# Cross-attention and quantised FFN on one core: another order of the score halves in the regular attention tiles

## The diff under test

In regular tiles the order of the eight halves becomes (0,0) (0,1) (1,0) (1,1) (2,0) (3,0) (2,1) (3,1), on all engines; the counts that engines wait for follow it. TensorE's o_proj of block 3 now stands before the scores of (2,1), and x_T of part 3 behind them. VectorE's inv_sum of (3,0) is no longer behind neg_max of (3,1) and the last ln1_stats.

```diff
+HALVES = [(0, 0), (0, 1), (1, 0), (1, 1), (2, 0), (3, 0), (2, 1), (3, 1)]
 # ScalarE, regular tiles
-                    if k in (0, SUBS - 1):
-                        x_lead(t + 1, k)
-                    exps(t, k, 0)
-                    if 0 < k < SUBS - 1:
-                        x_lead(t + 1, k)
-                    exps(t, k, 1)
...
+                    exps(t, 2, 0)
+                    x_lead(t + 1, 2)
+                    exps(t, 3, 0)
+                    exps(t, 2, 1)
+                    x_lead(t + 1, 3)
+                    exps(t, 3, 1)
 # VectorE, regular tiles
-                for k in range(0 if begins(t) else SUBS):
-                    neg_max(t, k, 0)
-                    if k:
-                        inv_sum(t, k - 1, 1)
-                    if k == SUBS - 1:
-                        x_trail(t + 1, k)
-                    x1(t - 1, 1 - par, k)
-                    if k >= 2:
-                        w_max(t, 0, [k - 2])
-                    neg_max(t, k, 1)
-                    if k < SUBS - 1:
-                        x_trail(t + 1, k)
-                    if nth2 is not None:
-                        ln1_stats(t + 2, par, nth2, k)
-                    inv_sum(t, k, 0)
-                if not begins(t):
-                    w_max(t, 1, [0, 1])
-                    inv_sum(t, SUBS - 1, 1)
...
+                neg_max(t, 2, 0)
+                inv_sum(t, 1, 1)
+                x1(t - 1, 1 - par, 2)
+                neg_max(t, 3, 0)
+                x_trail(t + 1, 2)
+                later_stats(2)
+                inv_sum(t, 2, 0)
+                x1(t - 1, 1 - par, 3)
+                neg_max(t, 2, 1)
+                w_max(t, 0, [0, 1])
+                inv_sum(t, 3, 0)
+                neg_max(t, 3, 1)
+                x_trail(t + 1, 3)
+                inv_sum(t, 2, 1)
+                later_stats(3)
+                w_max(t, 1, [0, 1])
+                inv_sum(t, 3, 1)
 # TensorE, scores: what a half waits for
-                    after(pe, "exps", t, 2 * (k - 1) + 1)
+                    after(pe, "exps", t, nth_half(t, k - 1, 1))
...
 # TensorE, regular tiles
-                    scores(t, par, k, 0)
-
-                    if k in (0, SUBS - 1):
-                        x_T(t + 1, 1 - par, k)
-                    if k == 0:
-                        scores(t, par, k, 1)
-                    o_proj(t - 1, k)
-                    if 0 < k < SUBS - 1:
-                        x_T(t + 1, 1 - par, k)
-                    if k:
-                        scores(t, par, k, 1)
...
+                    scores(t, par, 2, 0)
+                    o_proj(t - 1, 2)
+                    x_T(t + 1, ahead, 2)
+                    scores(t, par, 3, 0)
+                    o_proj(t - 1, 3)
+                    scores(t, par, 2, 1)
+                    x_T(t + 1, ahead, 3)
+                    scores(t, par, 3, 1)
```

More of the change, by code:

```diff
@@ L302, in nth_half @@
         def nth_half(t, k, hf):
-            return SUBS * hf + k if by_octets(t) else 2 * k + hf
+            return SUBS * hf + k if by_octets(t) else HALVES.index((k, hf))
         def halves(t):
-            return [(k, hf) for hf in range(2) for k in range(SUBS)] if by_octets(t) else \
-                [(k, hf) for k in range(SUBS) for hf in range(2)]
+            return [(k, hf) for hf in range(2) for k in range(SUBS)] if by_octets(t) else HALVES
         def x_bank(t, k):
@@ L745, in tile @@
             def tile(t, par, first):
-                for k in range(SUBS):
-                    if first:
+                if first:
+                    for k in range(SUBS):
                         x_lead(t + 1, k)
                         exps(t, k, 1)
-                        continue
-                    if k in (0, SUBS - 1):
-                        x_lead(t + 1, k)
-                    exps(t, k, 0)
-                    if 0 < k < SUBS - 1:
-                        x_lead(t + 1, k)
-                    exps(t, k, 1)
+                else:
+                    x_lead(t + 1, 0)
+                    exps(t, 0, 0)
+                    exps(t, 0, 1)
+                    exps(t, 1, 0)
+                    x_lead(t + 1, 1)
+                    exps(t, 1, 1)
+                    exps(t, 2, 0)
[4 more added lines that the diff above has]
+                    exps(t, 3, 1)
                 for s in SECOND_HALF:
@@ L1117, in first_half, with regular_half, later_stats @@
                     inv_sum(0, k, 1)
+            def regular_half(t, par, nth2):
+                def later_stats(k):
+                    if nth2 is not None:
+                        ln1_stats(t + 2, par, nth2, k)
+                neg_max(t, 0, 0)
+                x1(t - 1, 1 - par, 0)
+                neg_max(t, 0, 1)
+                x_trail(t + 1, 0)
+                later_stats(0)
+                inv_sum(t, 0, 0)
+                neg_max(t, 1, 0)
+                inv_sum(t, 0, 1)
+                x1(t - 1, 1 - par, 1)
+                neg_max(t, 1, 1)
+                x_trail(t + 1, 1)
+                later_stats(1)
+                inv_sum(t, 1, 0)
+                neg_max(t, 2, 0)
[15 more added lines that the diff above has]
+                inv_sum(t, 3, 1)
             def tile(t, par, nth2, first):
@@ L1121, in tile @@
                     first_half()
-                for k in range(0 if begins(t) else SUBS):
-                    neg_max(t, k, 0)
-                    if k:
-                        inv_sum(t, k - 1, 1)
-                    if k == SUBS - 1:
-                        x_trail(t + 1, k)
-                    x1(t - 1, 1 - par, k)
-                    if k >= 2:
-                        w_max(t, 0, [k - 2])
-                    neg_max(t, k, 1)
-                    if k < SUBS - 1:
-                        x_trail(t + 1, k)
-                    if nth2 is not None:
-                        ln1_stats(t + 2, par, nth2, k)
-                    inv_sum(t, k, 0)
-                if not begins(t):
-                    w_max(t, 1, [0, 1])
-                    inv_sum(t, SUBS - 1, 1)
+                else:
+                    regular_half(t, par, nth2)
                     w_inv(t, 0)
@@ L1500, in x_T @@
                 elif k == KT - 1 and not (isinstance(t, int) and t == 1):
-                    after(pe, "exps", t - 1, 2 * (SUBS - 2))
+                    after(pe, "exps", t - 1, HALVES.index((SUBS - 2, 0)))
                 elif k:
@@ L1547, in scores @@
                 elif hf and k:
-                    after(pe, "exps", t, 2 * (k - 1) + 1)
+                    after(pe, "exps", t, nth_half(t, k - 1, 1))
                 elif k >= 2:
-                    after(pe, "exps", t, 2 * (k - 2))
+                    after(pe, "exps", t, nth_half(t, k - 2, 0))
                 elif k:
@@ L1585, in p_T @@
                 else:
-                    after(pe, "exps", t, 2 * (SUBS - 2))
+                    after(pe, "exps", t, nth_half(t, SUBS - 2, 0))
                     if n == 0:
@@ L1708, in tile @@
                     first_half()
-                for k in range(0 if begins(t) else SUBS):
-                    scores(t, par, k, 0)
-                    if k in (0, SUBS - 1):
-                        x_T(t + 1, 1 - par, k)
-                    if k == 0:
-                        scores(t, par, k, 1)
-                    o_proj(t - 1, k)
-                    if 0 < k < SUBS - 1:
-                        x_T(t + 1, 1 - par, k)
-                    if k:
-                        scores(t, par, k, 1)
+                else:
+                    ahead = 1 - par
+                    scores(t, par, 0, 0)
+                    x_T(t + 1, ahead, 0)
+                    scores(t, par, 0, 1)
+                    o_proj(t - 1, 0)
+                    scores(t, par, 1, 0)
+                    o_proj(t - 1, 1)
+                    x_T(t + 1, ahead, 1)
+                    scores(t, par, 1, 1)
+                    scores(t, par, 2, 0)
[6 more added lines that the diff above has]
+                    scores(t, par, 3, 1)
                 for s in SECOND_HALF:
```

## The program it belongs to

```python
x = x + xattn(layernorm(x), ctx, ctx, ...)     # x: 2 x 2048 x 512, ctx: 2 x 77 x 512
x = x + ffn(layernorm(x), ...)                 # int8 values, inner width 1408
def xattn(q, k, v, ...):
    qh, kh, vh = heads(q @ Wq.T + bq), heads(k @ Wk.T + bk), heads(v @ Wv.T + bv)
    attn = softmax(einsum('bhqd,bhkd->bhqk', qh, kh) * 32 ** -0.5)
    return einsum('bhqk,bhkd->bhqd', attn, vh).merge_heads() @ Wo.T + bo
```

## Where the time went without the edit

| what | value |
|---|---|
| median of 3 runs | 630.26 us |
| profiled execution, its own time | 626.86 us |
| span of its trace | 625.1 us |
| PE busy | 588.0 us (94%) |
| DVE busy | 505.5 us (81%) |
| ACT busy | 392.0 us (63%) |
| POOL busy | 249.1 us (40%) |
| mean granted TensorE clock | 0.996 |

### Its profile

The page is one execution under the profiler, slowest core; times in us unless marked ns, Lnnn a source line. Parts: engine busy times, 40 slices in busy tenths (PEclk is TensorE's granted clock), DMA queues, the critical chain, the costliest instruction groups (busy, mean ns, idle before and its releaser), DMA issues. The chain is left out here.

```text
span 625.1 us, 11177 instructions
## 1 busy us (share of the span) xinstructions
PE 588.0 (94%) x3568; PEld 362.9 (58%) x3568; DVE 505.5 (81%) x1042; ACT 392.0 (63%) x1095; POOL 249.1 (40%) x296
## 2 busy tenths in 40 slices
PE   7999799989989999999998998999999999998996
PEld 4757476677776766767766655444444444443442
DVE  6989298698695895986965896999999988886986
ACT  2584495786777867967868746455554453699600
POOL 4247958659578587586635740000000000000110
PEclk9999899999999999999999999999999999999999
DMA  8804303522533335117137215331223144289757
GB/s 297 322 2 139 101 2 136 149 95 107 124 135 87 85 134 135 49 52 195 68 118 202 90 24 175 101 97 38 86 84 101 34 138 189 78 327 245 128 93 183
DMA packets 50800, 77.27 MB, mean 124 GB/s; under 512 B 35251, under 2 KB 36275, under 8 KB 45504
## 3 DMA queue, kind: packets, MB, share of 16 engines
q1 hardware_dynamic: 49536, 69.09, 34.1%
q0 software_dynamic: 1216, 7.61, 6.5%
HBM read 45.83 MB, written 22.55 MB: 109 GB/s over the span
## 5 line engine op out<-in xcount | busy, mean ns | idle before, releaser
L1823 PE MATMUL ps<-xqT,wguT 128*128 128x512 bf16 x680 | 148.1, 379 | 0.8 <-DVE x1in L1373 0.6
L714 ACT ACTIVATE pr<-ps,nmx 128x77 f32<-128x77 f32 x512 | 135.7, 378 | 14.4 <-DVE nmx L1023 13.8
L1823 PEld LDWEIGHTS ps<-xqT,wguT 128*128 128x128 bf16 x680 | 65.6, 98 | 82.9 <-DVE hs L1373 4.5
L871 ACT ACTIVATE sg<-ps,sgu_x 128x512 f32<-128x512 f32 x88 | 60.3, 687 | 75.6 <-PE ps L1823 71.7
L1626 PE MATMUL ps<-wo,oT 128*128 128x512 f32 x384 | 98.9, 403 | 2.3 <-DVE oT L1052 1.2
L655 POOL DMA_DIRECT2D out<-x1in x7 | 6.5, 923 | 229.5 <-DVE x1in L1437 229.5
L1527 PE MATMUL ps<-xT,wq 128*128 128x512 f32 x384 | 96.0, 399 | 1.4 <-DVE oT L1013 1.1
L1527 PEld LDWEIGHTS ps<-xT,wq 128*128 128x128 f32 x384 | 69.7, 188 | 22.2 <-issue 5.9
L1626 PEld LDWEIGHTS ps<-wo,oT 128*128 128x128 f32 x384 | 69.0, 188 | 20.2 <-issue 3.2
L579 POOL TENSOR_TENSOR pr<-pr,inv 128x512 f32<-128x512 f32 x64 | 67.4, 1053 | 5.0
L1861 PE MATMUL ps<-wdT,wguT 128*128 128x512 bf16 x308 | 67.2, 379 | 1.8 <-DVE wguT L1426 1.7
(11 more groups left out here) (142 smaller groups left out, 895.7 us busy)
## 6 DMA issues: line engine op xcount, KB each, us to landing
res<-x SPq DMA_DIRECT2D x8, 1024.0 KB, 5.4
out<-res SPq DMA_DIRECT2D x8, 1024.0 KB, 4.4
x1in<-out SPq DMA_DIRECT2D x8, 1024.0 KB, 5.1
xin<-x SPq DMA_DIRECT2D x7, 1024.0 KB, 6.5
out<-x1in POOLq DMA_DIRECT2D x7, 1024.0 KB, 8.0
stage<-w_gu SPq DMA_DIRECT2D x11, 512.0 KB, 3.5
h_dram<-x1in SPq DMA_DIRECT2D x22, 256.0 KB, 2.0
hs<-h_dram SPq DMA_DIRECT2D x2, 2816.0 KB, 11.5
```

The source lines that it names most:

```text
L714: m = act.activation(pr[:, k, h * KEYS:(h + 1) * KEYS], src, ACT.Exp, bias=nmx[:, k, at:at + 1], scale=-1.0, **sums)
L871: done(act.activation(sg[:, n % 2, :], ps[:, 2 * GU_BANK[n], :], ACT.Silu, scale=sgu_x[:, it:it + 1]), "silu")
L1823: m = pe.matmul(ps[:, 2 * GU_BANK[n] + part, :], wguT[:, k, part * I + it * P:part * I + (it + 1) * P], xqT[:, par, k, :], start=(k == 0), ...
```

## On the chip

The edit cost 2.3% of the run time.

The kernel takes 645.02 us (median of 4 runs, 643.81 to 646.73) against 629.92 us before: the ratio is 1.0234, with a 95% interval from 1.0179 to 1.029. That is 15.1 us, or 2.5 us in each of the six regular tiles. The profiled execution took 643.81 us, with a span of 642.1 us and a mean granted clock of 0.98; its span is 17.0 us longer than that of the trace before.

What follows compares the result with a forecast made beforehand. TensorE was taken to set the time in the regular attention tiles; a net loss of 1.1 to 2.7 us a tile, likeliest 1.8, times six gave 10.7 us slower: 641 us, range 634.5 to 648.

Steps and rivals of the forecast that it cites:

- The removed wait: TensorE before the transposes of the probabilities, regular tiles: the change removes a wait of 1.2 us in each of six.
- The new stall: TensorE before the scores of (3,1): shared PSUM banks make them wait for the exponentials of (2,1), idling over 2 us.
- The transposes behind it: Transposes of the probabilities after the query projection: start at 226.7 instead of 225.59, 1.1 us later, removed wait included.
- groups of matmuls: TensorE behind the stall: scores of (3,1) run from 222.7 to 223.7, the query projection, some 3 us, ends at 226.7.
- the loss behind the stall: Late probability copies, after VectorE's chain with ScalarE: up to 1.6 us more may be lost in a tile.
- The lateness itself: VectorE's sums and weight maxima, and its chain with ScalarE: run about 2 us later than the transposes.
- the slack: Spare time of the late probability copies: less than the lateness of about 2 us, so part of it may be lost.
- The way to the other side: Stall hidden as ScalarE reaches the exponentials of (2,1) some 2 us sooner: only the old wait goes, 623 us.

## Afterwards

### Why the prediction was right on the direction and short on the size

**The removed wait was right.** It was said that the wait for GpSimd before the transposes of the probabilities, 1.2 us in each of six tiles, would go. It went: no such wait is in the trace after, where GpSimd ends its product of (3,0) 1.1 us after the scores of (3,1) start (186.39 and 185.30), and the transposes start 3.7 us or more after them.

**The new stall was right, to a tenth of a microsecond.** It was said that the scores of (3,1), which share their PSUM banks with (2,1), would wait over 2 us for the exponentials of (2,1), because these now come behind the output projection of block 3. They wait 2.18 us in all six tiles. From the residual add of block 2, which the change leaves in place, to the start of these scores the forecast was 7.3 us (222.7 against 215.44), and the trace has 7.3 (185.30 against 177.99). The transposes behind it were forecast 1.1 us later than before; they come 0.9 later in the tile that kept its clock, 11.0 us behind that add (7.3, and 3.7 from 140.10 to 143.80) against 10.15 (215.44 to 225.59), because the forecast added 1.0 and 3.0 us for groups of matmuls whose followers start 0.83 and 2.87 us behind them. The Trainium skill's page "Perfetto Trace Analysis", section "Optimization Strategy", says that a gap which repeats on the engine that ought to be saturated can mean too little SBUF or PSUM; the trace agrees on the gap, which vanished when these scores got other banks, but the time then was 643.1 us and not that of before.

**The term that was mis-sized is the loss behind the stall.** It was put at 0 to 1.6 us a tile, likeliest 0.7, on the ground that VectorE and ScalarE would be late with the probability copies and that some of this would be hidden. Measured, the kernel grew by 15.1 us, 2.5 a tile, where the forecast had 10.7, 1.8 a tile (six times 1.8 is 10.8). With both limits behind the stall lifted (matmuls without use in TensorE's wait, VectorE's other work moved forward) 5.1 us were left, 0.85 a tile, which is the stall less the removed wait. The other 10.0 us, 1.7 a tile, are the loss behind the stall: just above the upper end of its term. The lateness itself was forecast well, about 2 us against the transposes: it starts on the next tile's queries 3.0 us behind their start where it was 1.2. What failed is the slack: more than half of that was taken to be hidden, and 1.64 us of it came out as a wait of TensorE in the tile that kept its clock.

**A mechanism was missing, and it added little.** After the stall the granted clock fell to 0.50 in five of the six tiles, and the next query projection took 4.15 to 5.46 us where it took 3.0 before. In the one tile that kept its clock TensorE instead waited 1.64 us for the late copies, and that tile was as long as the next (45.2 and 45.3 us); only the tile with the longest projection, 5.46 us, was clearly longer, 46.2. With nine matmuls without use in the stall the projections kept the full clock, but the copies were late (7.7 us of waits in six tiles, and in three of them the clock fell behind that wait), and the time was 646.0 us; with VectorE's work moved into its wait the copies were in time, but the clock still fell, and it was 647.8; with both it was 634.0, all three against 628.9 us of the kernel before beside them. So half clock and lateness run side by side, and either alone is enough to hold the time. The Trainium skill's page "TensorE: Matmul & The Clock Gate", section "HAM oscillation — how this bites in real kernels", tells of a kernel that waits in every step of its loop and starts its matmuls at the low clock each time. The trace agrees that the clock falls behind the repeated wait, in five tiles of six and with a wait on PSUM in place of one on DMA, but only in part on the start: the first twelve matmuls behind it took 0.90, 0.90, 0.99, 1.34 and 1.56 us in these five tiles, and 0.90 is their time at full clock.

**The way to the other side was wrongly drawn.** It was said that if the stall were hidden the time would be 623 us. With the scores of (3,1) in the banks of (3,0) the stall was gone and the time was 643.1 us: VectorE still started on the next queries 3.5 us behind the start of the transposes (1.2 before), TensorE waited up to 1.84 us for the copies, and in three tiles the clock fell after that wait instead. With VectorE's weight maxima moved forward as well it was 631.7 us, level with the kernel before (630.4 beside it), but the 6.9 us of the old wait were not won: other waits had taken their place.

**The main cause**, then: putting block 3's first half ahead moved work on TensorE and VectorE behind the last pair of scores and exponentials. TensorE gets a stall of 2.18 us a tile for one of 1.2, and behind it either of two limits, the half clock or VectorE's late work, costs 1.7 us more. With both lifted, 10 of the 15 us came back while the stall itself still stood. With the stall gone and VectorE still late the time was 14.2 us above that of before, half clock behind the late copies included. Why one tile of six kept its clock was not tried.

### What to carry to other kernels

When an order is changed, ask for each buffer that is used in turns which work now stands between its two uses; here the exponentials of block 3 had covered the turn of one bank pair, and pulling them forward laid it open. Follow the engine that is second in line to the next meeting point as well, since a delay there sets the time as soon as the first is mended. If undoing either of two suspects wins nothing, undo both before you acquit them.

### What was new of the hardware

Waits of 0.94 to 1.23 us in each tile of the kernel before left TensorE's clock at its full level: the projections behind them took 3.0 us. Idle times of 2.18 us, in a tile otherwise filled with matmuls, brought it to 0.50 in five tiles of six. Waits at the transposes of the tails, with 0.3 us more idle just behind them, lowered it in some tiles and not in others: with the scores in other banks after 1.81, 1.82 and 1.84 us, but not after 1.82, 1.66 and 0.73; with matmuls without use in the stall after 1.40, 1.43 and 1.65 us, but not after 1.39, 1.40 and 0.38. So no length of the wait alone parts the two in these runs.

The cost need not fall on the first matmuls behind the gap: in the tile shown the stall ended at 185.30, the twelve scores took their usual 0.90 us, and the stretch at 0.50 is the one from 187.0 to 190.2. In two other tiles the scores were slow at once (1.34 and 1.56 us). Nine matmuls without use in the wait held the clock at full level through the projections behind it (3.02 to 3.04 us in all six tiles), but in three tiles the clock fell at the next wait, as told above.
